# Attention weights in a decoder layer: scores made once, weights turned on TensorE

## The edit

The scores are made once, with queries on partitions. VectorE makes minus the scaled maximum of each row and head, ScalarE takes the exponential of each head with it as bias, TensorE transposes the eight heads' weights, and VectorE copies them from PSUM to where the weighted sums read them. The step lists of all engines are reordered, and steps move between rounds: most of the projection and scoring steps come one or two rounds earlier, the mixer's steps later. Some waits take other counts to suit. The core of the diff:

```diff
-            scoresT = wide[:, 1, :]
+            p_turn = wide[:, 1, :]
-            turn_qk = wide[:, 0, 0:512]
-            m_turn = wide[:, 0, 0:P]
+            turn_qk = wide[:, 1, 0:512]
 # GpSimd
                 def body(a, b, c, d, e, f, g):
-  deviation2(d), queries(a), keys(a), diagonal(b), history(d), present(d)
+  diagonal(b), present(g), deviation2(f), queries(a), keys(a), history(f)
 # ScalarE
-                def max_rows(u, p):
-                    need(act, A["mr"], u + 1)
-                    need(act, A["nm"], u - 1)
-                    nc.scalar.copy(m_row[p][:, :], m_turn[0:MROWS, :]).then_inc(A["mrow"], 1)
                 def exp_scores(u, p):
-                    need(act, A["nm"], u + 1)
-                    need(act, A["pn"], u - 1)
-                    need(act, A["pd"], u - 1)
-                    nc.scalar.activation(e_s[p][:, :], scoresT[:, :], ACT.Exp, scale=SCALE).then_inc(A["es"], 1)
+                    need(act, A["sc"], u + 1)
+                    need(act, A["nb"], u + 1)
+                    need(act, A["tp"], u - 1)
+                    for h in range(H):
+                        nc.scalar.activation(p_ts[p][:, h * P:h * P + P], scores[:, h * P:h * P + P], ACT.Exp, scale=SCALE,
+                                             bias=less[p][:, h:h + 1]).then_inc(A["ps"], 1)
                 def body(a, b, c, d, e, f, g):
-  rows_of_x(a), log_sums(e), inverse_sums(e), log_context(f), inverse_context(f), max_rows(d), exp_geo(d),
-  exp_scores(d), turned(c), key_rows(c), values(b), exp_history(e), exp_present(e)
+  exp_geo(c), exp_history(g), rows_of_x(a), key_rows(b), exp_present(g), exp_scores(c), turned(b),
+  log_context(g), inverse_context(g), values(a), log_sums(d), inverse_sums(d)
 # TensorE
                 def mask_scores(u, p):
-                    need(pe, A["qkT"], u + 1)
                     need(pe, A["mx"], u)
+                    need(pe, A["ps"], 8 * u)
-                def turn_max(u, p): ...
-                def score_turned(u, p): ...
-                def less_max(u, p): ...
-                def mask_turned(u, p):
+                def turn_weights(u, p):
+                    need(pe, A["ps"], 8 * (u + 1))
+                    need(pe, A["qkT"], min(u + 2, NB))
                     need(pe, A["es"], u)
                     for g in range(KVH):
-                        nc.tensor.matmul(scoresT[:, g * 512:g * 512 + 512], ident_b[:, :], mask_st[:, :],
-                                         start=True, stop=True)
+                        for i, r in enumerate(ORDER):
+                            h = g * REP + r
+                            mm = nc.tensor.transpose(p_turn[:, (g * REP + i) * P:(g * REP + i + 1) * P],
+                                                     p_ts[p][:, h * P:h * P + P], ident[:, :])
+                    mm.then_inc(A["tp"], 1)
                 def body(a, b, c, d, e, f, g):
-  turn_x(a), sums(e), weighted(e), score(d), mask_geo(d), output(e), score_geo(d), turn_max(d), score_turned(d),
-  turn_y(g), less_max(d), project(b), turn_rotated(c), turn_keys(e), turn_ends(c), mask_turned(c), mask_scores(c)
+  turn_rotated(b), turn_keys(g), turn_x(a), turn_ends(b), output(f), weighted(d), project(a), mask_geo(b),
+  mask_scores(b), turn_weights(c), sums(d), score_geo(b), turn_y(g), score(b)
 # VectorE
+                def less_max(u, p):
+                    need(dve, A["mx"], u + 1)
+                    need(dve, A["ps"], 8 * (u - 1))
+                    nc.vector.tensor_scalar(less[p][:, :], mx[p][:, :], -SCALE, None, ALU.mult).then_inc(A["nb"], 1)
+                def turned_weights(u, p):
+                    need(dve, A["tp"], u + 1)
+                    need(dve, A["pn"], u - 1)
+                    need(dve, A["pd"], u - 1)
+                    nc.vector.tensor_copy(e_s[p][:, :], p_turn).then_inc(A["es"], 1)
                 def body(a, b, c, d, e, f, g):
-  normalised(d), context(e), rotate_cos(a), rotate_sin(a), prefix_max(b), geo_max(b), decayed_weights(d),
-  attended(c), largest(b), directions(a), denominator(d), decayed_values(d), first_residual(c), moments(c),
-  variance(c), guarded(c), end_points(a), second_residual(e), numerator(d)
+  decayed_values(g), variance(f), rotate_cos(a), rotate_sin(a), guarded(f), numerator(g), context(g),
+  turned_weights(c), directions(a), normalised(f), end_points(a), second_residual(g), attended(d), largest(b),
+  less_max(b), prefix_max(a), decayed_weights(f), geo_max(a), first_residual(e), moments(e), denominator(f)
```

More of the change, by code:

```diff
@@ L31 @@
 ROWS = 80
-MROWS = 68
 ORDER = (0, 2, 1, 3)
@@ L98, in decoder_layer @@
         diag_mask = sb("diag_mask", [ROWS, REP * P])
-        pick_neg = sb("pick_neg", [ROWS, REP * P])
         had256 = sb("had256", [P, KC, C])
@@ L175, in decoder_layer @@
             qkT = sa("a_qkT", [P, 512])
-            mx = sa("a_mx", [P, KVH, 64])
-            m_row = sa("a_m_row", [MROWS, P])
+            mx = sa("a_mx", [P, H])
+            less = sa("a_less", [P, H])
+            p_ts = sa("a_p_ts", [P, H * P])
             k_row = sa("a_k_row", [ROWS, P])
@@ L220, in decoder_layer @@
             yt = bank[1][:, C:2 * C]
-            names = ("st t1 xT proj rc rs vs qq qk tq qkT dq red rw krow scan M gd sc mx mr mrow nm es geo eg pd pn ln inv "
+            names = ("nb ps tp t1 xT proj rc rs vs qq qk tq qkT dq red rw krow scan M gd sc mx es geo eg pd pn ln inv "
                      "att wo x1 bst agg bve rsb bxn kt e en ev evn se sev dnm num lnb invb y yt x2 st6 mv ve rstd").split()
@@ L237, in _ @@
                         for d, src in ((cos_t[:, :], t["cos"]), (sin_t[:, :], t["sin"]),
-                                       (dirs[:, :], t["dirs"]), (diag_mask[:, :], t["diag"]), (pick_neg[:, :], t["pick"]),
+                                       (dirs[:, :], t["dirs"]), (diag_mask[:, :], t["diag"]),
                                        (mask_ts[:, :], t["mask_ts"]), (mask_st[:, :], t["mask_st"])):
@@ L274, in _ @@
                     nc.gpsimd.memset(q_end[p][:, :, 16:64], 0.0).then_inc(s_kz, 1)
-                    nc.gpsimd.memset(mx[p][:, :, REP:64], 0.0).then_inc(s_kz, 1)
-                pool.wait_ge(s_kz, 12)
+                pool.wait_ge(s_kz, 10)
                 pool.wait_ge(s_init, N_INIT)
@@ L330, in body @@
                 def body(a, b, c, d, e, f, g):
-                    if d is not None:
-                        deviation2(*d)
+                    if b is not None:
+                        diagonal(*b)
+                    if g is not None:
+                        present(*g)
+                    if f is not None:
+                        deviation2(*f)
                     if a is not None:
@@ L335, in body @@
                         keys(*a)
[L336 to L340, removed]
+                    if f is not None:
+                        history(*f)
                 pipeline(pool, NB, 7, NB, body)
@@ L374, in turned @@
                     need(act, A["tq"], u + 1)
-                    need(act, A["st"], u - 1)
                     need(act, A["sc"], u - 1)
@@ L455, in body @@
                 def body(a, b, c, d, e, f, g):
+                    if c is not None:
+                        exp_geo(*c)
+                    if g is not None:
+                        exp_history(*g)
                     if a is not None:
                         rows_of_x(*a)
[L458 to L463, removed]
-                    if d is not None:
[L465 to L475, removed]
+                    if b is not None:
+                        key_rows(*b)
+                    if g is not None:
+                        exp_present(*g)
+                    if c is not None:
+                        exp_scores(*c)
+                    if b is not None:
+                        turned(*b)
+                    if g is not None:
+                        log_context(*g)
+                        inverse_context(*g)
+                    if a is not None:
+                        values(*a)
+                    if d is not None:
+                        log_sums(*d)
+                        inverse_sums(*d)
                 pipeline(act, NB, 7, NB, body)
@@ L484, in turn_x @@
                     need(pe, A["xT"], u)
-                    need(pe, A["att"], u - 4)
+                    need(pe, A["att"], u - 3)
                     pe.wait_ge(s_xin[u // 4], 16)
@@ L499, in project @@
                     need(pe, A["vs"], u)
-                    need(pe, A["x1"], u - 2)
-                    need(pe, A["x2"], u - 4)
+                    need(pe, A["ln"], u - 3)
+                    need(pe, A["x1"], u - 4)
                     if u == 0:
@@ L514, in turn_rotated @@
                     need(pe, A["qk"], u + 1)
-                    need(pe, A["mrow"], u)
+                    need(pe, A["qkT"], u)
+                    need(pe, A["es"], u - 1)
                     for j in range(2):
@@ L530, in mask_scores @@
                 def mask_scores(u, p):
```

(102 more changed lines are left out.)

## What the kernel has to compute

```python
scores = jnp.einsum('bhtd,bhsd->bhts', q, k) * scale
scores = jnp.where(causal, scores, NEG)
out = jax.nn.softmax(scores, axis=-1) @ v
...
geo = qp[..., :, None] * kp[..., None, :]
geo = jnp.where(causal, geo, NEG)
geo_out = jax.nn.softmax(geo, axis=-1) @ v
scales = head_scales[None, :, None, None]
out = out + scales * (geo_out - out)
out = out.transpose(0, 2, 1, 3).reshape(Bn, Tn, Cn)
return out @ Wo
```

## Where the time went without the edit

| what | value |
|---|---|
| median of 3 runs | 396.51 us (394.7 to 397.88) |
| the profiled execution: its time / its span | 394.91 us / 393.1 us |
| TensorE busy | 339.8 us (86%) |
| VectorE busy | 261.4 us (66%) |
| ScalarE busy | 213.4 us (54%) |
| GpSimd busy | 171.5 us (44%) |
| mean granted TensorE clock | 0.961 of full speed |

### One profiled run, no edit

One profiled execution on the slowest core, in us unless ns is written; L12 is line 12 of the kernel. 1 busy time (PEld: TensorE's weight loads), 2 busy tenths in 40 slices (PEclk: granted clock), 3 DMA queues, 4 the chain that ended last, 5 costly groups with the idle time before them and its releaser, 6 DMA issues. The chain is left out here.

```text
span 393.1 us, 7518 instructions
## 1 busy us (share of the span) xinstructions
PE 339.8 (86%) x2390; PEld 230.0 (58%) x2390; DVE 261.4 (66%) x754; ACT 213.4 (54%) x410; POOL 171.5 (44%) x207
## 2 busy tenths in 40 slices
PE   4886698979999999999999982587779999999774
PEld 1453444646565656555655541365569899887663
DVE  3354363776666867765767636148998999999442
ACT  1133546346755575557655662254556778766443
POOL 2123044145324432444134222105997897798700
PEclk9999989999999999999999987678989999999999
DMA  7970000000000000000000000000000000000000
GB/s 229 276 288 3 0 15 2 15 14 2 13 15 16 1 15 13 15 17 1 15 13 16 15 1 0 0 2 1 2 0 14 17 28 14 15 28 28 29 27 29
DMA packets 13735, 12.21 MB, mean 31 GB/s; under 512 B 2016, under 2 KB 13024, under 8 KB 13696
## 3 DMA queue, kind: packets, MB, share of 16 engines
q1 hardware_dynamic: 13696, 11.72, 9.7%
HBM read 9.62 MB, written 2.10 MB: 30 GB/s over the span
## 5 line engine op out<-in xcount | busy, mean ns | idle before, releaser
L292 POOL TENSOR_TENSOR a_q<-a_rot_c,a_rot_s 128x256 f32<-128x256 f32 x16 | 11.6, 724 | 73.8 <-DVE a_rot_s L725 73.8
L975 POOL TENSOR_TENSOR c_h<-c_h 128x512 f32<-128x512 f32 x32 | 40.0, 1277 | 6.9 <-DVE c_h L1292 6.9
L984 POOL TENSOR_TENSOR c_h<-c_h 128x512 f32<-128x512 f32 x32 | 39.9, 1274 | 0.0
L328 POOL TENSOR_TENSOR b_rstd<-b_ve,neg_half 128x1 f32<-128x1 f32 x16 | 8.8, 547 | 66.4 <-DVE b_ve L826 66.4
L1166 PE MATMUL wide<-had,c_h 128*128 128x128 f32 x256 | 32.6, 282 | 2.7 <-DVE c_yo L1338 2.7
L1166 PEld LDWEIGHTS wide<-had,c_h 128*128 128x128 f32 x256 | 30.8, 197 | 4.4 <-issue 4.4
L627 PE MATMUL bank<-w_o,a_att 128*128 128x256 f32 x128 | 30.4, 380 | 3.1 <-DVE w_o L776 2.3
L1273 DVE SCALAR_TENSOR_TENSOR c_z<-wide,w_step,c_s_row 128x512 f32<-128x512 f32 x32 | 23.9, 746 | 9.6 <-PE wide L1142 8.4
L627 PEld LDWEIGHTS bank<-w_o,a_att 128*128 128x128 f32 x128 | 24.1, 190 | 9.9 <-DVE a_att L794 3.0
L322 POOL TENSOR_TENSOR a_g_diag<-a_g_max,diag_mask 80x512 f32<-80x512 f32 x16 | 24.9, 1554 | 11.2 <-DVE a_g_max L787 11.2
L1142 PE MATMUL wide<-c_q_T,w_tern_all 128*128 128x256 bf16 x192 | 29.2, 288 | 0.7 <-DVE c_z L1273 0.6
(11 more groups left out here) (162 smaller groups left out, 887.1 us busy)
## 6 DMA issues: line engine op xcount, KB each, us to landing
x_res<-in_x SPq DMA_DIRECT2D x4, 512.0 KB, 6.1
b_vT<-in_ctxT SPq DMA_DIRECT2D x16, 128.0 KB, 2.4
out<-c_yo SPq DMA_DIRECT2D x16, 128.0 KB, 1.7
w_raw_all<-in_wg SPq DMA_DIRECT2D x1, 1024.0 KB, 7.5
w_raw_all<-in_wu SPq DMA_DIRECT2D x1, 1024.0 KB, 9.5
w_raw_all<-in_wd SPq DMA_DIRECT2D x1, 1024.0 KB, 11.6
w_o_raw<-in_Wo SPq DMA_DIRECT2D x4, 128.0 KB, 6.0
w_in<-in_Wq SPq DMA_DIRECT2D x1, 256.0 KB, 3.5
```

What stands on the lines that cost most here:

```text
L975: nc.gpsimd.tensor_tensor(h2[:, q, s, :], h1[:, q, :], h1[:, q + 2, :], ALU.subtract if s else ALU.add).then_inc(d_l2[q][s], 1)
L984: nc.gpsimd.tensor_tensor(h3[p][:, s, o, :], h2[:, 0, s, :], h2[:, 1, s, :], ALU.subtract if o else ALU.add).then_inc(d_l3[s], 1)
```

## Timing with the edit

Change in run time: -5.9%.

The changed kernel takes 372.9 us (median of 4 runs, 372.11 to 374.17) against 396.7 us (4 runs) of the kernel before: a ratio of 0.9408, 95% interval 0.9359 to 0.9457, so about 24 us less. Some executions take over 1.5% longer than the fastest of the same kernel; ratios leave these out, medians do not. The profiled execution has a span of 370.6 us, against 393.1. TensorE is busy 307.3 us (83%) instead of 339.8, VectorE 287.7 us (78%) instead of 261.4, ScalarE 225.4 us (61%) instead of 213.4.

A forecast was written before the change was run, and what follows sets the result against it. TensorE was taken to bound the attention stage. From 396.5 us, 19 go for its saved work, 5 return for waits and 3 for the drain: about 385 us, range 375 to 397 us.

The forecast's parts named there:

- Which engine bounds the stage: Steady part of the attention stage: TensorE sets the pace, busy 59.74 of 60 us, against VectorE 42.12 and ScalarE 36.58.
- the size of the work taken from TensorE: TensorE, per unit: 2.3 us go, 1.1 us come for eight transpositions, 1.2 us less; 19 us over 16 units.
- its four parts: TensorE work removed per unit: sixteen subtracting instructions 0.9 us, eight of the second scores 0.8, mask 0.4, small transposition 0.1.
- The waits and the drain: Waits take back 0.3 us a unit, 5 us; in the drain the longer path adds about 3 us.
- The length of a round: Steady attention stage: a unit costs 12.5 us before, from eight units in 100 us, and 11.3 us plus 0.3 of waits after.
- The load on the other engines: Per unit, ScalarE rises to some 9.3 us with eight exponentials of about 0.36 us, VectorE to some 10.1 us.
- The rival: Loop from scores to copy cannot be hidden; TensorE waits 1.5 us or more per unit, about 402 us; slower by over 1%: 0.14.

## Afterwards

### Why the prediction was right in kind and too small

The kernel is faster by about 24 us (ratio 0.9408, 0.9359 to 0.9457) because TensorE, which paced the attention stage, has 1.9 us less to do for each unit (busy 12.78 us of a round before, 10.88 after), and because the new order hides the longer chain that replaces this work. Both halves were shown. With the order changed but the work put back by repeated transpositions, the kernel took 392.53 us, 0.9979 of the kernel before (0.9938 to 1.002): nothing gained. With the operations changed but ScalarE's old order of the mixer's logarithm ahead of the exponentials, it took 406.75 us, 1.0143 of the kernel before (1.0036 to 1.0249). With that one call moved, it took 382.14 us, 0.9753 (0.9719 to 0.9786).

- **Which engine bounds the stage.** The prediction said that TensorE sets the pace in the steady rounds, and took it as the source of the gain. That held for the kernel before; in the changed kernel TensorE waits 0.59 us in each round.
- **The step that failed: the size of the work taken from TensorE.** The prediction let 2.3 us go from a unit (its four parts add up to 2.2) and 1.1 come, 1.2 us less, so 19 us over 16 units. The 1.1 held: the eight transpositions take 1.04 us. What goes was sized by what each further instruction of a group adds, and that was too little. The engine waits for nothing in such a round of the kernel before, so a group costs the time from its start to the start of the next one:

```profile
138.56 0.30 PE L553 MATMUL wide<-ident,a_mx 128*68 128x128 f32 x1
138.79 1.13 PE L567 MATMUL wide<-a_qkT 64*128 64x256 f32 x8
139.86 0.44 PE L644 MATMUL bank<-ident,b_y 128*128 128x128 f32 x2
140.22 1.16 PE L576 MATMUL wide<-a_m_row,pick_neg 4*128 4x128 f32 x16
141.31 1.56 PE L508 MATMUL bank<-w_qkv,a_xT 128*128 128x384 f32 x4
...
143.69 0.59 PE L559 MATMUL wide<-mask_st,ident_b 128*128 128x512 bf16 x2
144.12 0.59 PE L537 MATMUL wide<-mask_ts,ident_b 128*128 128x512 bf16 x2
```

  The transposed maxima take 0.23 us, the second scores 1.07, the subtracting products 1.09 and the mask 0.43: 2.82 us. In the first stage as a whole TensorE's busy time fell from 216.2 to 185.3 us, 30.9 us and not 19. These 11.9 us are nearly the whole miss: the forecast was 385 us, 11 us less than before, and the measured 372.9 us are 12 us below it, under the range of 375 to 397 us.
- **The waits and the drain.** The prediction gave back 5 us for waits and 3 us for the longer path after the last unit has entered, 8 us in all. TensorE's idle time in the first stage rose by 9.9 us, from 28.9 to 38.8: 2.9 us before the last entry and 7.0 us after it. So the sum was nearly right and the drain was put too low. Even so that stretch became 8.7 us shorter (53.35 against 62.05 us), because its work fell by more, from 53.35 to 37.61 us busy. Four more rounds are still full of TensorE work in the kernel before, and they shrink with it. Its first three windows after the last entry are

```profile
183.05:195.90 12.85, 12.80 (x93) 7.44 (x91) 8.66 (x24) 7.99 (x18) 4.65 (x7) 1.00 0.05 12
195.90:208.30 12.40, 12.40 (x91) 7.44 (x90) 8.56 (x24) 7.71 (x17) 4.65 (x7) 1.00 0.04 11
208.30:219.50 11.20, 11.20 (x87) 6.53 (x86) 7.28 (x21) 7.40 (x17) 4.26 (x6) 1.00 0.05 14
```

  and in the changed kernel, where projection and scores belong to younger units and so run out sooner,

```profile
170.78:182.03 11.25, 10.66 (x73) 6.19 (x72) 10.11 (x26) 8.39 (x23) 4.60 (x6) 1.00 0.05 15
182.03:191.08 9.05, 8.91 (x65) 4.77 (x64) 8.46 (x17) 7.58 (x21) 3.53 (x4) 1.00 0.05 14
191.08:198.57 7.49, 5.50 (x38) 3.05 (x37) 6.63 (x14) 5.94 (x18) 2.53 (x3) 1.00 0.06 18
```

  (first figure behind the window its length, then TensorE's busy time). With the new operations in the old order, exponentials first, the stretch was 58.70 us: 3.35 us of the 8.7 come with the work alone, the other 5.35 with the order on top of it. With the order alone and the work repeated it was 61.75 us.
- **The length of a round.** A unit was forecast at 11.6 us instead of 12.5 and measured at 11.48 instead of 12.83. That is close by luck: eight units had been counted in 100 us where 7.8 fit, and the gain of a round is 1.35 us (1.90 less work, 0.55 more waiting) and not 0.9 (1.2 and 0.3).
- **The load on the other engines.** VectorE was put at 10.1 us a unit; it is 54.24 of 60 us, 10.4 us of each round. Eight exponentials were priced at 0.36 us each, 2.9 us; they overlap and take 2.17 us. The Trainium skill, page "ScalarE: Activation LUTs", section "What ACT_TABLE_LOAD costs", gives 280 ns plus 0.833 ns per element for one with a pointer as bias, by which I estimate 387 ns here, and says that neighbours overlap; the trace agrees, with 395 ns for one, and shows the overlap to be larger than the 93 ns stated there: each further one adds 0.25 us.
- **The rival.** It was named that the loop of maximum, exponentials, transpositions and copy might not be hidden, at about 402 us. In this order it is hidden. It is real all the same: the kernel with the logarithm ahead of the exponentials ran into it, at 406.75 us and a wait of 1.40 us on TensorE per round.

What paces the changed kernel is no engine by itself. The Trainium skill, page "Perfetto Trace Analysis", section "Identifying the Most-Contended Engine", looks for the engine with the highest occupancy, and for TensorE names the share of time spent loading weights as one measure to use instead. Here matmuls keep TensorE busy 95% of the steady window and weight loads 55%, VectorE is busy 90%, and none of them paces it alone: the same eight transpositions added to TensorE lengthen the round by 0.66 us between the sums and the end points, and by 0.21 us ahead of the sums. A ring agrees with both, 11.49 us once round: VectorE's scan to rotation, ScalarE's scaling of the values, TensorE's sums, and ScalarE's list from their logarithm to the copy of the key row. TensorE's own work from the sums to the end points runs beside that list with 0.23 us to spare, which is why only 0.66 of the 0.88 us added there are seen.

Left open: what the round would gain from taking ScalarE's steps out of that list, the preparation of the second stage's weights (1.5 us of each round) first, was not tried. The second stage, whose code is the same, is 1.6 us shorter in the profiled execution (146.45 against 148.00 us), which no run was made for. Of the 8 us between the kernel with the operations in the old order, exponentials first, and the changed one (spans of 378.6 and 370.6 us), the stretches show 7.1 us less in the full rounds, 5.35 less after the last entry and 5.1 more in filling; which of the moved steps brings which part was not tried.

### What to carry to other kernels

Taking work from the engine that paces a pipeline pays only where the chain put in its place starts as soon as its inputs are there: look in the trace for the instruction that stands in front of it in its engine's list and waits for something else; one such call was worth 15 to 25 us here. Price work that is to go from an engine that never waits by the time from its start to the start of the next group: 2.82 us a unit here, where adding up single instructions gave 2.3. Price the rounds after the last unit as rounds that still have work, which shrink with it, and not as the latency of one unit. When no engine is full, go once round the waits and find the ring, then move work out of it.

### What was not expected of the hardware

With TensorE waiting 1.40 us for the exponentials in each round, and mostly busy otherwise, the granted clock fell in every second round: 0.59 over the 2.3 us behind one such wait, between full speed and the lower of its two levels (2.4 and 1.2 GHz), 1.00 over the 2.4 us behind the next. Over the full rounds it was 0.95 in that kernel and 1.00 in the changed one; its rounds alternated between 14.43 and 12.75 us, so the wait cost more than itself. The Trainium skill, page "TensorE: Matmul & The Clock Gate", section "What's actually happening", says that how busy the engine has been lately sets its clock, at half or full rate; the trace agrees that it falls behind waits, here behind every second wait of 1.40 us.
